# First attention of a decoder: the low halves of the weights from block 4 on made by GpSimd, and the layer-norm statistics of later batches placed at later steps

## The diff under test

Blocks 4 to 15 get their low halves from GpSimd, right after its two rotary additions of a step, and no longer from VectorE at the beginning of the next step. VectorE makes two batches' statistics at a time, in steps 3, 4, 16, 17, 21 and 23, and finishes each group's norm by itself, in steps 5, 18 and 25, with GpSimd's powers in the same steps. The rest is counts of semaphores that follow.

```diff
@@ -266,7 +266,13 @@
             return src, WH[w][:, :, cols], WL[w][:, :, cols]
 
 
-        LN_PARTS = ((slice(0, GROUP), GROUP), (slice(GROUP, B), B + 8))
+        STATS_AT = {3: (4, 5), 4: (6, 7), HEADS0: (8, 9), HEADS0 + 1: (10, 11), HEADS0 + 5: (12, 13), HEADS0 + 7: (14, 15)}
+        NORMS_AT = {5: 1, HEADS0 + 2: 2, HEADS0 + 9: 3}
+        POWERS_AT = NORMS_AT
+
+        def ln_done(g):
+            return (GROUP + 8) * (g + 1)
+
         NEXT = B - GROUP
 
 
@@ -378,9 +384,15 @@
             def _(pool):
                 nc.gpsimd.memset(minus_half[:], -0.5).then_inc(half_set, 1)
                 pool.wait_ge(half_set, 1)
-                def powers(part):
-                    some, n = LN_PARTS[part]
-                    pool.wait_ge(ln0, n + 8)
+                def split_weights(i):
+                    src, hi, lo = parts(i)
+                    pool.wait_ge(weights_rounded, i + 1)
+                    pool.wait_ge(weights_split, i)
+                    nc.gpsimd.tensor_tensor(lo, src, hi.bitcast(F32), ALU.subtract).then_inc(weights_split, 1)
+
+                def powers(g):
+                    some = slice(g * GROUP, (g + 1) * GROUP)
+                    pool.wait_ge(ln0, ln_done(g))
                     nc.gpsimd.tensor_tensor(rstd12[:, some], var12[:, some], minus_half[:, some], ALU.pow).then_inc(rstd_ready, 1)
                     nc.gpsimd.tensor_tensor(rstd[:, some], var_eps[:, some], minus_half[:, some], ALU.pow).then_inc(rstd_ready, 1)
 
@@ -399,11 +411,14 @@
                 powers(0)
                 for t in range(STEPS):
                     step(t, t % 2)
+                    if t + 1 < HEADS0:
+                        for i in split_at(t + 1):
+                            split_weights(i)
                     if t > HEADS0 and t % HEADS0 in (4, 5):
                         add_const(t // HEADS0 - 1, t % HEADS0 - 4)
-                    if t == 6:
-                        powers(1)
-                pool.wait_ge(ln0, B + 23)
+                    if t in POWERS_AT:
+                        powers(POWERS_AT[t])
+                pool.wait_ge(ln0, ln_done(NG - 1) + 7)
                 nc.gpsimd.tensor_tensor(rstd[:, 0:NEXT], var_eps[:, 0:NEXT], minus_half[:, 0:NEXT], ALU.pow).then_inc(rstd_ready, 1)
 
             @block.scalar
@@ -512,20 +527,20 @@
                     dve.wait_ge(weights_rounded, i + 1)
                     nc.vector.tensor_tensor(lo, src, hi.bitcast(F32), ALU.subtract).then_inc(weights_split, 1)
 
-                def group_stats(g):
-                    dve.wait_ge(x_loaded[g], 16)
-                    for b in range(g * GROUP, g * GROUP + GROUP):
+                def some_stats(some):
+                    dve.wait_ge(x_loaded[some[0] // GROUP], 16)
+                    for b in some:
                         nc.vector.bn_stats(stats[:, b, :], X[:, b, :]).then_inc(ln0, 1)
 
-                def both_norms(part):
-
-                    some, n = LN_PARTS[part]
+                def both_norms(g):
+
+                    some, n = slice(g * GROUP, (g + 1) * GROUP), ln_done(g) - 8
                     dve.wait_ge(ln0, n)
                     finish_stats(nc, dve, ln0, n, stats[:, some, :], mean[:, some], var_eps[:, some], ln_tmp[:, :, some], LN_EPS)
                     nc.vector.tensor_scalar(var12[:, some], ln_tmp[:, 4, some], (1.0 + LN_EPS) / D, LN_EPS * LN_EPS, ALU.mult, ALU.add).then_inc(ln0, 1)
 
                 def normalise(b):
-                    dve.wait_ge(rstd_ready, 1 if b < GROUP else 3)
+                    dve.wait_ge(rstd_ready, b // GROUP * 2 + 1)
                     if b >= GROUP:
                         dve.wait_ge(x_transposed, b)
                     dst = first_xn(b) if b < GROUP else xn[:]
@@ -533,7 +548,7 @@
 
                 def add_h(b):
 
-                    dve.wait_ge(rstd_ready, 2 if b < GROUP else 4)
+                    dve.wait_ge(rstd_ready, b // GROUP * 2 + 2)
                     wait(dve, h_added, 2 * b)
                     nc.vector.tensor_scalar(h_of[:], batch(X, b), one(mean, b), one(rstd, b), ALU.subtract, ALU.mult).then_inc(h_added, 1)
                     dve.wait_ge(h_added, 2 * b + 1)
@@ -574,9 +589,6 @@
                         nc.vector.scalar_tensor_tensor(flat(oT_lo[:]), PO[:], bv_col[:, (r - 4) % HEADS0:(r - 4) % HEADS0 + 1], flat(oT_hi[:]).bitcast(F32),
                                                        ALU.add, ALU.subtract).then_inc(oT_lo_ready, 1)
 
-                    if g == 0 and r > 0:
-                        for i in split_at(r):
-                            split_weights(i)
                     if 0 < g < NG and r in (6, 8):
                         restate(g, (r - 6) // 2)
                     if g + 1 < NG and r in prepared_at(g):
@@ -587,7 +599,7 @@
                         add_h(g * GROUP + r - (HEADS0 - GROUP))
                     if r == 8 and g == NG - 1:
                         dve.wait_ge(restated, NEXT)
-                        finish_stats(nc, dve, ln0, B + 16, stats[:, 0:NEXT, :], mean[:, 0:NEXT], var_eps[:, 0:NEXT], ln_tmp[:, :, 0:NEXT], LN_EPS)
+                        finish_stats(nc, dve, ln0, ln_done(NG - 1), stats[:, 0:NEXT, :], mean[:, 0:NEXT], var_eps[:, 0:NEXT], ln_tmp[:, :, 0:NEXT], LN_EPS)
                     if live(u, STEPS):
                         dve.wait_ge(exps_done, u + 1)
                         nc.vector.reciprocal(inv_sum[:, r % 2, :], exp_sum[:, r % 2, :]).then_inc(inv_ready, 1)
@@ -605,16 +617,16 @@
                             split_weights(STAGES + 1)
                         rope(s, r % 2, r, 1)
                     if g == 0:
-                        if r in (3, 4, 5):
-                            group_stats(r - 2)
-                        if r == 6:
-                            both_norms(1)
                         if r == 12:
                             add_h(0)
+                    if s in STATS_AT:
+                        some_stats(STATS_AT[s])
+                    if s in NORMS_AT:
+                        both_norms(NORMS_AT[s])
                     if r == 3 and 0 < g < NG:
                         add_out(g - 1)
 
-                group_stats(0)
+                some_stats(range(GROUP))
                 both_norms(0)
                 dve.wait_ge(ln0, GROUP + 8)
                 for b in range(GROUP):
```

## The computation

```python
x = x + _L0_attn_ref(_layernorm(x, axis=-1), wq, bq, wk, bk, wv, bv, wo, bo, ln_g, ln_b)

def _L0_attn_ref(h, ...):          # 16 heads of 128
    residual = h
    x = (h - mu) * jax.lax.rsqrt(var + EPS) * ln_g + ln_b
    q = rope((x @ wq.T + bq).reshape(b, s, N_HEADS, D_K))
    k = rope((x @ wk.T + bk).reshape(b, s, N_HEADS, D_K))
    v = (x @ wv.T + bv).reshape(b, s, N_HEADS, D_K)
    attn = jnp.einsum('bihd,bjhd->bhij', q, k) * scale
    attn = jax.nn.softmax(jnp.where(causal, -jnp.inf, attn), axis=-1)
    o = jnp.einsum('bhij,bjhd->bihd', attn, v).reshape(b, s, N_HEADS * D_K)
    return o @ wo.T + bo + residual
```

## The kernel as it stood

| | before |
|---|---|
| median of 3 runs | 999.65 us |
| profiled execution, its own time | 1000.2 us |
| span in its trace | 998.4 us |
| TensorE busy | 936.3 us (94%) |
| VectorE busy | 795.0 us (80%) |
| ScalarE busy | 709.2 us (71%) |
| GpSimd busy | 359.3 us (36%) |

### Its profile

How to read it: one execution, slowest core, us unless ns; L and a number is a source line. 1 busy time by engine, 2 the same in 40 slices (tenths; PEclk the granted TensorE clock), 3 DMA queues, 4 the chain that set the end, 5 groups by cost and what they waited for, 6 DMA issues and landing times. The chain is left out here.

```text
span 998.4 us, 19509 instructions
## 1 busy us (share of the span) xinstructions
PE 936.3 (94%) x6587; PEld 780.0 (78%) x6603; DVE 795.0 (80%) x1558; ACT 709.2 (71%) x1973; POOL 359.3 (36%) x323
## 2 busy tenths in 40 slices
PE   8789999999999999999969988788999989999998
PEld 4678888888889888898968876667778789875554
DVE  5999988888878797888827889889999754476885
ACT  5878877888778887777732347599999735448882
POOL 2343333433434334433300120166655310006882
PEclk9999999999999999999999997999999999999999
DMA  6423000000000000200125000000000000008762
GB/s 212 122 79 88 21 24 24 25 23 23 24 23 24 24 22 25 59 23 24 47 80 141 1 1 1 1 2 2 2 2 2 2 1 2 1 27 279 239 221 85
DMA packets 62084, 50.58 MB, mean 51 GB/s; under 512 B 18273, under 2 KB 53537, under 8 KB 61985
## 3 DMA queue, kind: packets, MB, share of 16 engines
q1 hardware_dynamic: 61984, 49.34, 16.7%
HBM read 36.74 MB, written 2.23 MB: 39 GB/s over the span
## 5 line engine op out<-in xcount | busy, mean ns | idle before, releaser
L391 POOL TENSOR_TENSOR roped_q<-roped_q,sin_q 128x512 f32<-128x512 f32 x64 | 82.9, 1295 | 261.9 <-DVE sin_q L553 261.9
L459 ACT ACTIVATE P<-banks,neg_max 128x128 f32<-128x128 f32 x256 | 90.4, 368 | 26.4 <-DVE neg_max L571 25.8
L391 POOL TENSOR_TENSOR roped_k<-roped_k,sin_k 128x512 f32<-128x512 f32 x64 | 82.9, 1296 | 45.5 <-DVE sin_k L553 45.5
L1745 ACT ACTIVATE win_P<-banks,win_neg_max 128x128 f32<-128x128 f32 x256 | 91.0, 382 | 4.9 <-DVE win_neg_max L1832 4.3
L499 ACT ACTIVATE oT_hi<-banks,bv_col 128x512 fp32r<-128x512 f32 x64 | 43.9, 687 | 67.5 <-PE banks L727 67.5
L1678 POOL TENSOR_TENSOR win_P<-win_P,win_inv 128x512 f32<-128x512 f32 x64 | 66.5, 1040 | 52.7 <-DVE win_inv L1837 52.6
L468 ACT ACTIVATE sin_q<-banks 64x512 f32<-64x512 f32 x128 | 75.9, 593 | 3.4 <-PE banks L37 1.1
L468 ACT ACTIVATE sin_k<-banks 64x512 f32<-64x512 f32 x128 | 75.8, 592 | 3.0 <-PE banks L37 0.8
L698 PE MATMUL banks<-roped_k,roped_q 128*128 128x128 f32 x512 | 68.3, 277 | 8.1 <-ACT banks L449 8.1
L683 PE MATMUL banks<-WO_lo,oT_hi 128*128 128x256 f32 x256 | 73.3, 286 | 2.4 <-DVE oT_lo L574 2.3
L552 DVE SCALAR_TENSOR_TENSOR roped_k<-banks,qk_bias,cos 128x512 f32<-128x512 f32 x64 | 48.0, 750 | 30.6 <-ACT sin_k L468 30.3
(11 more groups left out here) (439 smaller groups left out, 3093.0 us busy)
## 6 DMA issues: line engine op xcount, KB each, us to landing
PT<-blocks SPq DMA_DIRECT2D x630, 16.0 KB, 1.8
ret_V<-moe_gate_rows SPq DMA_DIRECT2D x16, 512.0 KB, 4.8
ctx<-moe_gate_rows SPq DMA_DIRECT2D x16, 512.0 KB, 5.5
X<-in_x SPq DMA_DIRECT2D x4, 512.0 KB, 6.8
stage<-in_wqT SPq DMA_DIRECT2D x4, 512.0 KB, 4.0
stage<-in_wvT SPq DMA_DIRECT2D x4, 512.0 KB, 6.6
stage<-in_woT SPq DMA_DIRECT2D x4, 512.0 KB, 4.9
ctx<-in_ctxT SPq DMA_DIRECT2D x4, 512.0 KB, 4.5
```

The costliest lines, as they stand in the source:

```text
L391: nc.gpsimd.tensor_tensor(roped[w][:, p, :], roped[w][:, p, :], sin_part[w][:], ALU.add).then_inc(roped_sum[w], 1)
L459: ins = nc.scalar.activation(P[:, :, i, :], SC[:, i * 128:(i + 1) * 128].rearrange("p (q n) -> p q n", n=Q), ACT.Exp, bias=neg_max[:, r % ...
L1745: ins = nc.scalar.activation(P[:, h % 2, s, i, :], SC[2 * (h % 2) + s][:, i * 128:(i + 1) * 128], ACT.Exp, bias=neg_max[:, h % 2, at:at + ...
```

## Forecast, written ahead of the run

The prediction took VectorE as the first group's limit, later TensorE, with about 8 us to win; minus about 3.3 us taken back, that left 4.7 us less: 995.0 us, 8 times in 10 between 991.5 and 998.3 us.

## On the chip

Change in run time: +1.2%.

The kernel after takes 1011.62 us (median of 6 runs, 1007.85 to 1012.96) where the kernel before took 999.56 us in the same runs: a ratio of 1.0116, 95% interval 1.0094 to 1.0137. It is 12 us slower. The profiled execution took 1011.89 us.

A forecast was written before the change was run, and what follows sets the result against it.

The forecast's parts named there:

- The change takes some 16 us from VectorE, so it stops being the limit.: First group, steps 2 to 12: 12 subtractions of 1.21 to 1.93 us and 8 of 12 statistics leave VectorE.
- about 8 us to win: First group: TensorE's idle time with smaller waits is about 8 us, all that can be won.
- A block on GpSimd meets little more than the product with the inverse sums, 0.3 us a step, which is hidden.: VectorE's SBUF work beside GpSimd's blocks: slowing of up to 1.4 us a block possible, 0.3 us a step expected, hidden.
- The row of 1.93 us for 1.21 us beside an addition: Profile row cited: VectorE's subtraction takes 1.93 us and not 1.21 while GpSimd adds, so blocks may slow VectorE.
- The later statistics fall where VectorE has room, and cost nothing.: Later batches, where TensorE is the limit: the statistics moved there cost 0, as VectorE has room.
- VectorE's 2.7 idle us in 12: From 144 us: TensorE has no idle time and VectorE 2.7 us of it, taken as room for statistics.
- Transfers that start late cost 2 us, once.: Block 6 ready at about 40.2 us, ten transfers start at about 40.7; TensorE's product comes some 2 us later, once.
- 3.3 us in all: Total taken back from the 8 us to win, about 3.3, leaving 4.7 us less.
- GpSimd takes 2.6 us for a block.: GpSimd's subtraction of a block of 1024: 2.6 us, from 1.29 us for adding 128x512.
- The way to the other side: GpSimd's blocks slow VectorE by 1.4 us each, later loads hold transfers 0.4 us a step: about 1003 us; slower 0.07.

## Looking back

### Why the prediction was wrong

It said 995.0 us, 4.7 us less; the change made the kernel 12 us slower (999.56 to 1011.62 us). The main cause is that GpSimd's subtractions of the weights hold up VectorE: with that part of the change alone the kernel took 1006.17 us, and when the same subtractions were cut to four columns, with TensorE's products the same in number and shape, 999.99 us. In the traces of the two, the first group of batches is 8.0 us shorter without them; 5.8 us of that lie in six steps in which one of VectorE's operations is held, while the steps between them agree to 0.01 us. Up to 2 us, in the first steps, may be low halves that come late. The second cause is the new place of the statistics and norms, 4.0 us in the second group.

- **The change takes some 16 us from VectorE, so it stops being the limit.** This step failed first. VectorE was busy for 11.86 of 12 us, and the prediction took each microsecond of that as one of the path. But a subtraction stood between VectorE's maximum and its reciprocal, where VectorE has to wait for ScalarE's exponentials of that same maximum. With it gone VectorE idles there for 0.91 us, in some steps up to 1.6 us for TensorE's transposes. In the kernel where each of the twelve was cut to 4 columns, the first group of batches became 1.0 to 1.5 us shorter, where the prediction has about 8 us to win, and the kernel as a whole no faster (999.99 us, ratio 0.9986 to 1.0017). Six of its steps in a row were as long as before to 0.04 us, with 1.2 to 1.3 us of VectorE's work gone from each.
- **A block on GpSimd meets little more than the product with the inverse sums, 0.3 us a step, which is hidden.** The mechanism was named, its size and its place were wrong. In the kernel after that product took 1334 ns in the mean for 693, the normalisations 864 for 414, and an operation on 128 x 4 elements 2.22 us for 0.17, ending with GpSimd's instruction to 0.01 us. Little of it is hidden, as these operations stand behind the wait: with the subtractions alone the three groups lose 8.2 us, and the first group of batches is 8.0 us longer than with the cut ones. The three groups of the kernel after from 26 to 125 us:

```profile
L609 DVE TENSOR_TENSOR P<-P,inv_sum 128x512 f32<-128x512 f32 x11 | 14.7, 1334 | 0.4
...
L547 DVE TENSOR_SCALAR xn<-X,mean,rstd 128x256 f32<-128x256 f32 x4 | 3.5, 864 | 4.8 <-PE banks L651 4.8
L59 DVE TENSOR_TENSOR ln_tmp<-ln_tmp 128x4 f32<-128x4 f32 x1 | 2.2, 2221 | 0.0
```

  It is a standstill until the subtraction or addition ends, not a sharing: seven of the eleven products were held, by 0.54 to 1.31 us, and each of the seven ended 0.55 us behind GpSimd's subtraction, whenever it had started; the other four took 0.69 us. With each subtraction cut into eight pieces, on top of the part of the change that moves them, the product fell from 1122 to 761 ns. The Trainium skill, SBUF — State Buffer, section "Who interferes with whom", says that an instruction of VectorE with two inputs in SBUF contends with one of GpSimd that reads SBUF, and of the pair of ports that the two share, that whoever issues first has it for the whole instruction while the other blocks fully. The trace agrees for GpSimd's additions and subtractions: the maximum, which reads PSUM, stayed at 0.68 us beside them, and the product did not stay at 0.69. It does not for GpSimd's small powers, which read SBUF too and in the kernel before held neither this product nor a subtraction of VectorE's, as a row further down shows. The row of 1.93 us for 1.21 us beside an addition, which the prediction cited, was this standstill already; read as a ratio of slowing, and not as "until the other ends", it gave too little.
- **The later statistics fall where VectorE has room, and cost nothing.** Wrong. In the second group each pair of statistics lengthened its step by some 0.66 us and each norm by 1.8 to 1.9 us, 6.4 us together; 2.4 us came back in the steps between and behind them. With this placing alone the kernel took 1002.61 us, a ratio of 1.0011 whose interval (0.9996 to 1.0026) takes in no change, as the first group became 1.7 to 2.2 us shorter. VectorE's 2.7 idle us in 12 are waits for ScalarE inside a ring: maximum, exponentials, inverse sums, rotary products, next maximum, 7.13 us long, with TensorE's step at 7.37 us in most cases, so there is 0.2 us of slack in a step. Work between the rotary products and the maximum lengthens the ring whatever the busy share. The same work, put into the wait for the exponentials, cost nothing: 998.3 us, a ratio of 0.998 (0.9968 to 0.9993).
- **Transfers that start late cost 2 us, once.** They did start late, at 41.61 us for 38.76, but TensorE waited for a transfer no more than 0.3 us. This term is nought. The prediction takes off 3.3 us in all and says only of these 2 us where they come from; no row stands behind the other 1.3.
- **GpSimd takes 2.6 us for a block.** Right: 2.4 us.
- **The way to the other side**, GpSimd's blocks holding VectorE by more than they take away, was what happened, at about 0.7 us a block (8.0 us over twelve) and not 1.4; but with a relief near nought and 4 us in the second group it ended at 1011.6 and not at 1003 us.

The parts do not add up exactly. Measured in the traces at the start of the same VectorE operation near the end of the second group, the subtractions alone cost 6.6 us and the placing alone 3.2 us or, counted from the first maximum on, 1.8 us; both together 10.3 us. The first group's gain from fewer statistics, 1.7 to 2.2 us while VectorE subtracts, shrinks to 1.0 us beside GpSimd's subtractions (6.0 us lost from the first maximum on, where they alone lose 7.0), as the product rose to 1334 ns from 1122 there. TensorE's clock was granted at 0.80, 0.92 and 0.86 in three stretches of this run, the lower of its two levels (1.2 and 2.4 GHz) for part of each, after waits of up to 2.8 us; what that cost was not isolated. It can be little in the first of them: the step from VectorE's first maximum to its second took 8.17 us there, and 8.19 us with the subtractions alone and a granted clock of 1.00.

### What to carry to other kernels

Before work like this is taken from the busiest engine, look at what stands behind it in that engine's list: if it is a wait for another engine's answer to something that it sent just before, the work was free, and if a pair of engines goes round in a ring, only what lies outside the waits of the ring counts, not the busy share. The same reading finds the free place: between the request and the answer. And an elementwise operation moved to GpSimd should be priced by VectorE's operations with two inputs in SBUF that come while it runs, each held until it ends; here VectorE's `tensor_scalar` was held too.

### What the runs showed of the hardware

- GpSimd's subtraction of 128 x 1024 takes 2.39 us as one instruction, and as eight of 128 x 128 it takes 3.38 us with VectorE idle beside it, 0.46 us a piece, and 4.26 us where two operations of VectorE with two inputs in SBUF fall into it: two of the pieces then take 0.90 us.
- Operations as small as 128 x 4 with a duration of 0.17 us are held like large ones: 1.16 us beside an addition, 2.22 us beside a subtraction. A chain of small ones should not stand beside GpSimd's additions or subtractions of whole tiles.
- VectorE's normalisation, an operation with one tile from SBUF and two columns of scalars, is held too: 1.03 us for 0.41, ending 0.15 us behind GpSimd's subtraction (92.17 and 92.02 us). The Trainium skill, SBUF — State Buffer, section "Who interferes with whom", counts `tensor_scalar` among the operations that can take the pair of ports that VectorE shares with GpSimd; the trace agrees. The transpose, 0.71 us inside a subtraction too, was not held, nor were the statistics (0.41 us) inside additions.
- Not every instruction of GpSimd holds VectorE. In the kernel before, the product runs at its 0.69 us inside a power of 128 x 12 that takes 2.27 us:

```profile
71.70 2.27 POOL L385 TENSOR_TENSOR rstd<-var_eps,minus_half 128x12 f32<-128x12 f32 x1
...
72.30 0.69 DVE L597 TENSOR_TENSOR P<-P,inv_sum 128x512 f32<-128x512 f32 x1
```
